# Loads issued in two steps, and the condition's router rows moved ahead of block 1

## The edit

Condition and modulation weights came in one transfer (`first_rows`, 96 KB). Now the condition comes with its router weights in one (`cond_rows_in`, 36 KB, SyncE's queue) and the modulation weights in another (64 KB, ScalarE's queue). Block 0 of x is issued behind the condition. All other loads wait until the condition has landed; the first half of the shared up weights is then issued by ScalarE, behind its table load. The product of the condition with its router weights stands between the two half products of block 0 and the product of block 1, where it stood behind shared step 0; GpSimd fills its operand ahead of `modulate(1)`, and VectorE copies its result out between block 1's rescale and residual. One product of zeros ahead of block 1's product is gone.

```diff
--- before.py
+++ after.py
@@ -51,7 +51,7 @@
 FAR = -3.0e38
 WARM_BEFORE = 10
 WARM_BETWEEN = 2
-WARM_AFTER = 2
+WARM_AFTER = 1
 
 GATES_AFTER = 12
 LOGITS_AFTER = {3: (0, 1), 4: (2,), 5: (3,)}
@@ -81,7 +81,7 @@
 POOL_LOWS = sum(low_on_pool(n) for n in range(NS))
 
 
-def build(nc, xT, first_rows, w_up, w_down, small_rows, outT):
+def build(nc, xT, cond_rows_in, w0, w_up, w_down, small_rows, outT):
     gate_dram = nc.dram_tensor("gate_dram", (NB * E, BLK), F32, kind="Internal").ap()
     with ExitStack() as ctx:
         def sb(name, shape, dt=F32):
@@ -92,20 +92,21 @@
 
 
         x = sb("x", [C, N])
-        first = sb("first", [C, BATCH + C])
-        cond, mod_w = first[:, 0:BATCH], first[:, BATCH:]
+        cond_router = sb("cond_router", [C, BATCH + E])
+        cond, cond_router_w = cond_router[:, 0:BATCH], cond_router[:, BATCH:]
+        mod_w = sb("mod_w", [C, C])
         up_w = sb("up_w", [C, (2 * CH + E) * C])
         up_hi = sb("up_hi", [C, (2 * CH + E) * C], F32R)
         up_lo = sb("up_lo", [C, (2 * CH + E) * C], F32R)
         down_w = sb("down_w", [C, (CH + E) * C])
         down_hi = sb("down_hi", [C, (CH + E) * C], F32R)
         down_lo = sb("down_lo", [C, (CH + E) * C], F32R)
-        small = sb("small", [128, 4 * E + 128 + NB * E])
-        router_w = small[:, 0:2 * E]
-        bias = small[:, 2 * E:3 * E]
-        order = small[:, 3 * E:4 * E]
-        eye = small[:, 4 * E:4 * E + 128]
-        both_shares = small[0:2 * NB * E, 4 * E + 128:]
+        small = sb("small", [128, 3 * E + 128 + NB * E])
+        router_w = small[:, 0:E]
+        bias = small[:, E:2 * E]
+        order = small[:, 2 * E:3 * E]
+        eye = small[:, 3 * E:3 * E + 128]
+        both_shares = small[0:2 * NB * E, 3 * E + 128:]
 
 
         router_both = sb("router_both", [C, PAD + 128], F32R)
@@ -171,7 +172,7 @@
         gate_rows_ps = misc_ps[0:NB * E, 0, :]
 
 
-        in_first, in_small = sem("in_first"), sem("in_small")
+        in_cond, in_mod_w, in_small = sem("in_cond"), sem("in_mod_w"), sem("in_small")
         in_x = [sem(f"in_x{b}") for b in range(NB)]
         in_up_s = [sem(f"in_up_s{h}") for h in range(2)]
         in_up_r, in_down_s, in_down_r = sem("in_up_r"), sem("in_down_s"), sem("in_down_r")
@@ -224,11 +225,12 @@
 
         @block.sync
         def _(sp):
+            sp.dma_start(cond_router[:], cond_rows_in).then_inc(in_cond, 16)
             sp.dma_start(x[:, tok(0)], xT[:, tok(0)]).then_inc(in_x[0], 16)
+            sp.wait_ge(in_cond, 16)
             sp.dma_start(x[:, tok(1)], xT[:, tok(1)]).then_inc(in_x[1], 16)
-            sp.dma_start(up_w[:, 0:SH // 2], w_up[:, 0:SH // 2]).then_inc(in_up_s[0], 16)
+            sp.dma_start(up_w[:, SH // 2:SH], w_up[:, SH // 2:SH]).then_inc(in_up_s[1], 16)
             sp.dma_start(small[:], small_rows).then_inc(in_small, 16)
-            sp.dma_start(up_w[:, SH // 2:SH], w_up[:, SH // 2:SH]).then_inc(in_up_s[1], 16)
             for b in range(2, NB):
                 sp.dma_start(x[:, tok(b)], xT[:, tok(b)]).then_inc(in_x[b], 16)
             sp.dma_start(down_w[:, 0:SD], w_down[:, 0:SD]).then_inc(in_down_s, 16)
@@ -252,7 +254,7 @@
 
         @block.scalar
         def _(act):
-            act.dma_start(first[:], first_rows).then_inc(in_first, 16)
+            act.dma_start(mod_w[:], w0).then_inc(in_mod_w, 16)
 
             def copy(out, in_):
                 return nc.scalar.activation(out, in_, ACT.Copy)
@@ -260,6 +262,8 @@
 
             act.wait_ge(eps_ready, 1)
             nc.scalar.activation(table[:], eps[0:1, :], ACT.Sqrt)
+            act.wait_ge(in_cond, 16)
+            act.dma_start(up_w[:, 0:SH // 2], w_up[:, 0:SH // 2]).then_inc(in_up_s[0], 16)
             act.wait_ge(demod_mm, 1)
             nc.scalar.activation(demod_root[:], demod_ps, ACT.Sqrt, bias=eps[:]).then_inc(demod_root_done, 1)
 
@@ -338,10 +342,11 @@
                 return nc.vector.tensor_tensor(out, a, b, ALU.subtract)
 
             nc.vector.memset(zeros.bitcast(F32), 0.0).then_inc(zeros_ready, 1)
-            dve.wait_ge(in_first, 16)
+            dve.wait_ge(in_cond, 16)
             nc.vector.scalar_tensor_tensor(ys_sq[:], cond, 1.0 / C, cond, ALU.mult, ALU.mult).then_inc(squares_ready, 1)
-            mult(mod_sq[:], mod_w, mod_w).then_inc(squares_ready, 1)
             nc.vector.tensor_scalar(ys[:], cond, XSCALE, None, ALU.mult).then_inc(ys_ready, 1)
+            dve.wait_ge(in_mod_w, 16)
+            mult(mod_sq[:], mod_w[:], mod_w[:]).then_inc(squares_ready, 1)
             dve.wait_ge(ys_ready, 1)
             dve.wait_ge(in_x[0], 16)
             for h in range(2):
@@ -368,6 +373,8 @@
                 dve.wait_ge(x1_hi_done, h + 1)
                 sub(x1_lo[:, half(h)], x1[:, half(h)], x1_hi[:, half(h)]).then_inc(x1_lo_dve, 1)
             rescale(tok(1), mod_ps[1], BPB, 3)
+            dve.wait_ge(cond_rows_mm, 1)
+            nc.vector.tensor_copy(cond_rows[:], cond_rows_ps).then_inc(cond_rows_done, 1)
             residual(tok(1), mod_ps[1], 3)
 
             def wide(ap):
@@ -437,10 +444,7 @@
                 dve.wait_ge(act_done, n + 1)
                 dve.wait_ge(mul_ready, n + 1)
                 mult(hidden[:, n % RING, :], activated[:, n % ARING, :], up_ps[:, 2 * (n % 2) + 1, :]).then_inc(hidden_done, 1)
-                if n == 0:
-                    dve.wait_ge(cond_rows_mm, 1)
-                    nc.vector.tensor_copy(cond_rows[:], cond_rows_ps).then_inc(cond_rows_done, 1)
-                elif n + 1 < NB:
+                if 0 < n < NB - 1:
                     rescale(tok(n + 1), mod_ps[n + 1], (n + 1) * BPB, n + 3)
                     residual(tok(n + 1), mod_ps[n + 1], n + 3)
                 gate_step(gates_later)
@@ -503,6 +507,9 @@
                 nc.gpsimd.tensor_tensor(by_batch(xy[:, tok(b)]), by_batch(x[:, tok(b)]), batches(ys, b * BPB, BPB),
                                         ALU.mult).then_inc(xy_pool, 1)
 
+            pool.wait_ge(in_cond, 16)
+            pool.wait_ge(router_zero, 1)
+            nc.gpsimd.tensor_copy(router_cond[:, PAD:PAD + E], cond_router_w).then_inc(router_cond_done, 1)
             pool.wait_ge(ys_ready, 1)
             modulate(1)
             pool.wait_ge(up_hi_s, 1)
@@ -510,17 +517,15 @@
             pool.wait_ge(up_hi_s, 2)
             pool.wait_ge(x1_lo_dve, 2)
             up_low(1)
-            pool.wait_ge(in_small, 16)
-            pool.wait_ge(router_zero, 1)
-            nc.gpsimd.tensor_copy(router_cond[:, PAD:PAD + E], router_w[:, E:2 * E]).then_inc(router_cond_done, 1)
             modulate(2)
             modulate(3)
             pool.wait_ge(up_hi_s, 3)
             up_low(2)
             up_low(3)
+            pool.wait_ge(in_small, 16)
             pool.wait_ge(router_zero, 2)
             for table in (router_hi, router_both):
-                nc.gpsimd.tensor_copy(table[:, PAD:PAD + E], router_w[:, 0:E]).then_inc(router_hi_done, 1)
+                nc.gpsimd.tensor_copy(table[:, PAD:PAD + E], router_w).then_inc(router_hi_done, 1)
             for b in range(1, NB):
                 pool.wait_ge(x1_hi_done, b + 2)
                 sub(x1_lo[:, tok(b)], x1[:, tok(b)], x1_hi[:, tok(b)]).then_inc(x1_lo_pool, 1)
@@ -529,7 +534,7 @@
                     sub(down_lo[:, 0:SD], down_w[:, 0:SD], down_hi[:, 0:SD]).then_inc(down_lo_s, 1)
                 if b == 1:
                     pool.wait_ge(router_hi_done, 2)
-                    sub(router_both[:, PAD + NB * E:PAD + NB * E + E], router_w[:, 0:E], router_hi[:, PAD:PAD + E]).then_inc(router_split, 1)
+                    sub(router_both[:, PAD + NB * E:PAD + NB * E + E], router_w, router_hi[:, PAD:PAD + E]).then_inc(router_split, 1)
             def low(n):
                 pool.wait_ge(hi_done, n + 1)
                 sub(hid_lo[:, n % RING, :], hidden[:, n % RING, :], hid_hi[:, n % RING, :]).then_inc(lo_pool, 1)
@@ -559,7 +564,7 @@
                 return nc.tensor.matmul(out, w_lo, v_hi, start=False, stop=last)
 
             def modulated(b):
-                nc.tensor.matmul(mod_ps[b], mod_w, xy[:, tok(b)], start=True, stop=True).then_inc(mod_mm, 1)
+                nc.tensor.matmul(mod_ps[b], mod_w[:], xy[:, tok(b)], start=True, stop=True).then_inc(mod_mm, 1)
 
             def keep_busy(times):
 
@@ -574,20 +579,16 @@
             keep_busy(WARM_BETWEEN)
             for h in range(2):
                 pe.wait_ge(xy_dve, h + 1)
-                nc.tensor.matmul(mod_half_ps[h], mod_w, xy[:, half(h)], start=True, stop=True).then_inc(mod_mm, 1)
-
+                nc.tensor.matmul(mod_half_ps[h], mod_w[:], xy[:, half(h)], start=True, stop=True).then_inc(mod_mm, 1)
+
+            pe.wait_ge(router_cond_done, 1)
+            for b in range(NB):
+                last = nc.tensor.matmul(cond_rows_ps, router_cond[:, bass.ds(PAD - E * b, 2 * NB * E)],
+                                        cond[:, bass.ds(b * BPB, BPB)], start=b == 0, stop=b == NB - 1)
+            last.then_inc(cond_rows_mm, 1)
             keep_busy(WARM_AFTER)
```

(18 more changed lines are left out.)

## The computation

```python
# x: 64 x 32 x 128 (2048 tokens of 128 channels), cond: 64 x 128 (one row per batch)
ys  = cond / sqrt(128)
d   = rsqrt((ys * ys) @ (weight * weight) + 1e-8)                 # 64 x 128
x1  = x + ((x * ys[:, None, :]) @ weight) * d[:, None, :]         # modulated layer and residual
t   = cond broadcast over the 32 tokens of its batch
shared = sum over e in 0..1 of (silu(x1 @ s_w1[e].T) * (x1 @ s_w3[e].T)) @ s_w2[e].T / 2
s      = sigmoid(concat([x1, t]) @ W_router.T)                    # 8 experts
gates  = top 2 of s + router_bias, their s divided by the sum of the two
routed = sum over e in 0..7 of gelu(x1 @ r_w1[e].T) @ r_w2[e].T * gates[:, e]
out    = x1 + (shared + routed) / 4
```

## Baseline

| | before |
| --- | --- |
| median of 3 runs | 100.64 us |
| the profiled execution's own time | 99.71 us |
| its span in the profile | 97.5 us |
| PE busy | 91.9 us (94%) |
| DVE busy | 72.2 us (74%) |
| ACT busy | 67.4 us (69%) |
| POOL busy | 44.2 us (45%) |
| chain that ended last, share of PE | 86% |
| the same, share of DMA | 4% |
| granted TensorE clock, mean | 0.999 |

### Its profile

The page is one execution under the profiler, slowest core; times in us unless marked ns, Lnnn a source line. Parts: engine busy times, 40 slices in busy tenths (PEclk is TensorE's granted clock), DMA queues, the critical chain, the costliest instruction groups (busy, mean ns, idle before and its releaser), DMA issues.

```text
span 97.5 us, 1289 instructions
## 1 busy us (share of the span) xinstructions
PE 91.9 (94%) x396; PEld 72.7 (75%) x396; DVE 72.2 (74%) x128; ACT 67.4 (69%) x118; POOL 44.2 (45%) x47
## 2 busy tenths in 40 slices
PE   5599999999999999999999999999999999999960
PEld 5486866868787887878787888878787888878740
DVE  1269769999639898865498969699796987699630
ACT  5018777964996859747977877787778777877600
POOL 3053998695008989493222531505504333405500
PEclk9999999999999999999999999999999999999999
DMA  1989700000000000129984665655555567400203
GB/s 34 280 247 389 309 3 0 0 0 7 0 0 0 0 3 0 27 80 325 307 304 165 207 203 197 185 180 184 200 188 169 200 196 231 152 0 26 81 0 108
DMA packets 6965, 12.65 MB, mean 130 GB/s; under 512 B 784, under 2 KB 1296, under 8 KB 6960
## 3 DMA queue, kind: packets, MB, share of 16 engines
q1 hardware_dynamic: 6672, 12.36, 38.4%
q10 hardware_dynamic: 288, 0.23, 0.8%
HBM read 11.47 MB, written 1.11 MB: 129 GB/s over the span
## 4 chain that ended last, share of the span: by engine, by line
PE 86%; DMA 4%; POOL 4%; DVE 2%; ACT 1%; issue 0%; DVEq 0%
PE acc_ps L557 12%; PE acc_ps L558 11%; PE acc_ps L559 11%; PE up_ps L557 11%; PE up_ps L558 11%; PE up_ps L559 11%; DMA first<-first_rows 4%; PE misc_ps L558 3%; PE misc_ps L557 3%; PE misc_ps L559 3%; POOL x_lo L490 2%; PE misc_ps L562 2%; POOL down_lo L490 2%; PE acc_ps L562 1%; PE misc_ps L668 1%; PE acc_ps L567 1%
## 5 line engine op out<-in xcount | busy, mean ns | idle before, releaser
L490 POOL TENSOR_TENSOR hid_lo<-hidden,hid_hi 128x512 fp32r<-128x512 f32 x20 | 25.8, 1294 | 40.0 <-ACT hid_hi L258 40.0
L557 PE MATMUL up_ps<-x_hi,up_hi 128*128 128x512 f32 x50 | 20.8, 415 | 0.0
L558 PE MATMUL up_ps<-x_lo,up_hi 128*128 128x512 f32 x50 | 19.9, 398 | 0.0
L559 PE MATMUL up_ps<-x_hi,up_lo 128*128 128x512 f32 x50 | 19.8, 395 | 0.0
L557 PE MATMUL acc_ps<-hid_hi,down_hi 128*128 128x512 f32 x48 | 19.2, 400 | 0.1
L558 PE MATMUL acc_ps<-hid_lo,down_hi 128*128 128x512 f32 x48 | 19.0, 396 | 0.0
L559 PE MATMUL acc_ps<-hid_hi,down_lo 128*128 128x512 f32 x48 | 18.9, 393 | 0.0
L258 ACT ACTIVATE hid_hi<-hidden 128x512 fp32r<-128x512 f32 x28 | 17.5, 624 | 0.5 <-DVE hidden L335 0.5
L322 ACT ACTIVATE up_ps<-up_ps 128x512 f32<-128x512 f32 x20 | 11.6, 582 | 6.0 <-PE up_ps L559 6.0
L286 ACT ACTIVATE activated<-up_ps 128x512 f32<-128x512 f32 x16 | 9.6, 598 | 7.9 <-PE up_ps L559 7.5
L335 DVE TENSOR_TENSOR hidden<-activated,up_ps 128x512 f32<-128x512 f32 x16 | 10.9, 684 | 5.5 <-PE up_ps L559 3.2
(11 more groups left out here) (102 smaller groups left out, 129.3 us busy)
## 6 DMA issues: line engine op xcount, KB each, us to landing
gate_wide<-gate_dram SPq DMA_DIRECT2D x32, 256.0 KB, 3.3
x<-xT SPq DMA_DIRECT2D x4, 256.0 KB, 4.9
outT<-xy SPq DMA_DIRECT2D x3, 256.0 KB, 3.3
up_w<-w_up SPq DMA_DIRECT2D x2, 256.0 KB, 5.6
up_w<-w_up SPq DMA_DIRECT2D x1, 512.0 KB, 7.0
down_w<-w_down SPq DMA_DIRECT2D x1, 512.0 KB, 7.7
down_w<-w_down SPq DMA_DIRECT2D x1, 256.0 KB, 6.2
outT<-xy SPq DMA_DIRECT2D x1, 128.0 KB, 1.9
```

Of the source, the lines that this page charges most:

```text
L490: return nc.gpsimd.tensor_tensor(out, full, upper, ALU.subtract)
L557: nc.tensor.matmul(out, w_hi, v_hi, start=first, stop=False)
L558: nc.tensor.matmul(out, w_hi, v_lo, start=False, stop=False)
L559: return nc.tensor.matmul(out, w_lo, v_hi, start=False, stop=last)
```

## Measured

The edit cost 0.68% of the run time.

| | before | after |
| --- | --- | --- |
| median of 22 runs each | 100.22 us | 100.91 us |
| lowest to highest | 99.62 to 100.70 | 100.10 to 101.66 |
| the profiled execution's own time | 99.71 us | 100.88 us |
| its span | 97.5 us | 98.7 us |
| PE busy | 91.9 us (94%) | 92.7 us (94%) |

The ratio is 1.0068, with a 95% interval of 1.0045 to 1.0092: the change made the kernel slower by 0.7%, or 0.69 us by the medians.

A forecast was written before the change was run, and what follows sets the result against it. The prediction took the kernel as bound by TensorE, PE busy 94% of the span. One filler product less, about 0.21 us, and an earlier start were to sum to 0.5 to 0.8 us: 100.0 us, range 99.3 to 100.8.

The forecast's parts named there:

- The router rows: Behind shared step 0: the condition's router products were to keep their 0.59 us and only move ahead of block 1's product.
- its gain at step 1: Start of shared step 1: near 10.5 instead of 11.33 us, with the PE-bound rest carrying the gain to the end.
- The earlier start of the chain: First loads: with the single transfer split, the weights were to land 0.6 to 1 us sooner, near 3.5 us.
- the 0.3 us by which block 1's product was to end sooner: Ahead of shared step 0: block 1's modulated product was to end near 9.0 instead of 9.31 us.
- Block 1 of x was put at 6.5 us: Loads of x: block 1, issued near 3.0 instead of 1.18 us, was to land near 6.5 instead of 5.26.
- The way to the slower side: Shared step 2: x's block 2 lands after 11 us, step 2 starts late, 101.2 us; slower by over 0.5%: chance 0.12.

## Afterwards

### Why the prediction was wrong

The prediction said 100.0 us, 0.5 to 0.8 us earlier than the kernel before, whose first three runs had a median of 100.64; over 22 runs each the time went up by 0.69 us, from 100.22 to 100.91.

**The router rows were priced as mere time, and that was the step that failed.** The prediction said that the condition's router rows, eight matmuls of 16 columns, keep their 0.59 us and only move ahead of block 1's modulated product. The 0.59 us was read behind shared step 0, where TensorE already ran at 2.4 GHz; even there the first product behind them took 0.43 instead of 0.23 us, so they cost 0.79. In the new place TensorE is still at 1.2 GHz, and they take 0.97 us. What matters more, they hold it at 1.2 GHz. In the profile after, block 1's product took 1.90 instead of 1.16 us, pairs of 256-column matmuls of step 0 took 0.43 instead of 0.24 us, and the lower rate lasted to 13.3 us instead of 8.2 to 9.3. This is the main cause of the slowdown. With the old loads and the eight light matmuls in the new place the kernel was 0.9% slower than before (101.32 us, ratio 1.0086), and with wide matmuls of about the same length in that place it was as fast as before (100.17 us, ratio 1.0003). With the changed loads, the rows put back behind step 0 and wide products of zeros in their stead, it took 99.72 us, 0.8% less than before and 1.5% less than the changed kernel. From the Trainium skill, TensorE: Matmul & The Clock Gate, section "What's actually happening": the throttled state is the default, and activity releases it. With the old loads the traces agree: the release came between 8.2 and 9.3 us with wide matmuls there and at about 12 us with light ones, with the engine counted as busy in both.

**The light matmuls did it together with the late start of the work.** In the changed kernel TensorE stood idle for 1.40 us just ahead of the half products. With that stretch filled by six more products of zeros, and the light matmuls left in the new place, the second half product already ran at the higher rate (0.59 instead of 1.06 us) and the kernel took 99.33 us. So either remedy was enough by the medians. Neither is certain in one execution: of the ten with the rows put back, one stayed at the lower rate to 13.9 us and took 102.08 us.

**The rest of the kernel was taken as unchanged, and it was not.** The prediction carried its gain at step 1 to the end as it was. From the second product of step 1 to the last addition the changed kernel takes 1.04 us less (81.51 against 82.55), as equal rows of 512-column matmuls run about 1.5% faster in it (27 of them in 6.21 instead of 6.31 us). The traces of all five kernels that were built from the changed one show it, and none of the five that were built from the kernel before. Without it the change would have cost about 1.7 us (an estimate, 0.69 and 1.04). That the time missed the forecast by so little is luck to this extent. What makes these matmuls faster stays open.

**The earlier start of the chain was half right.** It said that the modulation weights land near 3.5 us and that the chain therefore starts earlier. They were in use by 2.92 us (the demodulation product began at 3.48 instead of 4.79 us), but none of it reached the half products, which began at 5.94 against 6.01 us. They also need block 0 of x, and the sum took no term for it. Issued second, it took 4.19 us and landed at 5.36. So nothing of the 0.3 us by which block 1's product was to end sooner could come from there, and TensorE stood idle for 1.40 us instead.

**Block 1 of x was put at 6.5 us and was used at 8.22**, because its transfer was sized by the fastest of the old ones, 3.4 us, and took about 5.5. In the changed kernel itself this was nearly hidden, as TensorE at 1.2 GHz was free for block 1's product only at 9.50 us and the operand was ready at 9.27. It shows where the rate is high: with six more products of zeros TensorE waited 1.30 us for block 1, and the granted clock fell to 0.50 behind it in the profiled execution. That kernel still took only 99.33 us by the median.

**The way to the slower side was named wrongly.** The prediction had block 2 of x landing late and shared step 2 waiting for the low parts of its weights, 101.2 us. Step 2's weight load did wait 0.50 us for them instead of 0.39, but under TensorE's own work. The time came out near that figure for another reason.

**The loads were not shown to gain anything.** The changed kernel (ratio 1.0068) lies 0.2 to 0.5% below the old loads in its order of matmuls (1.0086 and 1.0114), with intervals that overlap, and with the rows put back it lies 0.8% below the kernel before. The 1.04 us behind step 1 are 1.0%, so they are enough for both. Ahead of step 1 the traces show no gain: it began at 13.71 us in the changed kernel, and at 12.87 and 13.25 with the old loads and light matmuls in the same place. The idle stretch was not shown to cost time by itself: 1.99 instead of 1.10 us of idle time ahead of the demodulation product left the kernel at 100.36 us, ratio 0.9998. A gap between that product and the half products, with wide matmuls after it and the old loads, was not tried. Each run has one trace, so how the moment of the change of rate spreads over executions is known from the times alone.

### What to carry to other kernels

A product moved to a time before TensorE has reached its higher rate costs more than its rows say: read its price from rows at that rate, and look at how long the rate stays low behind it. In this kernel the small matmuls belonged behind the change of rate, though the early slot looked free, and products of zeros were a better filler there. And when a load is split to land sooner, follow every operand of the next product: the start moves only with the one that lands last. Compare equal rows of work far from the change too: here they differed by about 1.5%, which over 80 us was more than the whole difference of the medians. Before calling such a difference chance, look whether the traces of the other runs fall into the same two groups.

### What the runs showed of the hardware that was not expected

- Two unbroken rows of work, and two moments at which TensorE's rate rose: with eight matmuls of 16 columns (0.97 us) in the row it rose at about 12 us, and with 256-column matmuls of about the same length (0.99 us, with two of 16 columns) by 9.3 us.
- The granted clock in the profile's windows reads 1.00 over the first 13 us of both kernels, though pairs of matmuls take 0.43 us in one part and 0.24 in another; only after a fall from the higher level (0.71, 0.50, 0.94) did it show the lower one. Durations of equal matmuls are the safer reading. The Trainium skill, TensorE: Matmul & The Clock Gate, section "Seeing it yourself", says that the clock's trace events have been seen to be unreliable, and the traces agree.
- Two versions of a program can run the same row of matmuls at different speeds at the same granted clock: 27 of 512 columns took 6.29 to 6.31 us in five traces of one version and its variants, and 6.20 to 6.22 us in five of the other. That is about 3.5 ns of 233 for each; the cause is open.
- The 36 KB of the condition took 1.9 us when issued first and 3.63 us when issued behind 256 KB on the same queue, each time with 64 KB on another queue.
